# Image tokens of a fusion transformer: block-diagonal matmuls over strided columns replaced by 64x64 quadrant matmuls over a phase-ordered image, and the text load moved to ScalarE's queue

**Trace summary.** One profiled execution on the slowest core, in us unless ns is written; L12 is line 12 of the kernel. 1 busy time (PEld: TensorE's weight loads), 2 busy tenths in 40 slices (PEclk: granted clock), 3 DMA queues, 4 the chain that ended last, 5 costly groups with the idle time before them and its releaser, 6 DMA issues. The chain is left out here.

```text
span 2526.4 us, 51717 instructions
## 1 busy us (share of the span) xinstructions
PE 2250.3 (89%) x21154; PEld 1155.9 (46%) x21154; DVE 1751.1 (69%) x2174; ACT 1264.0 (50%) x2369; POOL 198.9 (8%) x229
## 2 busy tenths in 40 slices
PE   7979999999998599988885899998849999999999
PEld 3336666666664232225651666665513333333333
DVE  0047777777773646765987888887477777777777
ACT  0165555555555344436347788888523333333333
POOL 0001111111110000000110111110000000000000
PEclk9979999999999799999998999999669999999999
DMA  9000000000000000000000000000010000000000
GB/s 271 0 1 2 2 2 2 2 2 2 2 2 1 1 1 1 1 1 1 3 2 1 2 2 2 2 2 2 1 39 8 5 8 9 9 8 9 5 8 13
DMA packets 12989, 27.62 MB, mean 11 GB/s; under 512 B 7764, under 2 KB 10836, under 8 KB 11604
## 3 DMA queue, kind: packets, MB, share of 16 engines
q1 hardware_dynamic: 8928, 20.65, 2.5%
q10 hardware_dynamic: 3828, 3.67, 0.6%
HBM read 19.53 MB, written 4.78 MB: 10 GB/s over the span
## 5 line engine op out<-in xcount | busy, mean ns | idle before, releaser
L1252 ACT ACTIVATE e_silu<-banks 128x984 f32<-128x984 f32 (+3 forms) x209 | 207.1, 991 | 429.1 <-PE banks L1190 427.4
L1279 DVE TENSOR_TENSOR e_prod<-banks,e_silu 128x984 f32<-128x984 f32 (+3 forms) x209 | 247.1, 1182 | 140.7 <-ACT e_silu L1252 132.2
L823 DVE TENSOR_TENSOR a_sc<-banks,const 128x1168 f32<-128x1168 f32 x128 | 175.5, 1371 | 150.2 <-PE banks L670 150.2
L1283 DVE TENSOR_TENSOR e_hg<-banks,e_prod 128x984 f32<-128x984 f32 (+3 forms) x209 | 247.0, 1182 | 7.2
L1190 PE MATMUL banks<-normed,e_w 64*128 64x492 f32 (+2 forms) x836 | 228.8, 624 | 0.0
L1215 PE MATMUL banks<-e_hg,e_w 128*64 128x492 f32 (+2 forms) x836 | 218.3, 601 | 0.7 <-DVE e_hg L1283 0.7
L1195 PE MATMUL banks<-normed,e_w 64*128 64x492 f32 (+2 forms) x836 | 207.8, 574 | 0.3 <-DVE e_prod L1279 0.3
L1652 ACT ACTIVATE s_pr<-s_pr,s_mx 128x128 f32<-128x128 f32 x512 | 156.7, 393 | 18.4 <-DVE s_mx L1713 18.4
L683 PE MATMUL banks<-a_sc,a_xt 128*64 128x292 f32 x1024 | 155.1, 423 | 0.8 <-ACT a_gs L764 0.8
L747 ACT ACTIVATE a_relu<-banks 128x584 f32<-128x584 f32 x128 | 84.1, 657 | 108.0 <-PE banks L639 105.1
L764 ACT COPY a_gs<-banks 128x584 f32<-128x584 f32 x128 | 83.8, 655 | 96.4 <-PE banks L688 96.4
(11 more groups left out here) (235 smaller groups left out, 4161.5 us busy)
## 6 DMA issues: line engine op xcount, KB each, us to landing
image<-in_x SPq DMA_DIRECT2D x4, 2048.0 KB, 16.6
out_h<-resid SPq DMA_DIRECT2D x18, 246.0 KB, 2.0
resid<-in_txt SPq DMA_DIRECT2D x1, 4096.0 KB, 39.5
spare<-in_const ACTq DMA_DIRECT2D x1, 1417.0 KB
e_w<-in_w SPq DMA_DIRECT2D x4, 340.0 KB, 5.5
w_tok<-in_wtok SPq DMA_DIRECT2D x2, 400.0 KB, 6.2
c_raw_pick<-in_const SPq DMA_DIRECT2D x1, 704.0 KB, 8.2
const<-in_const ACTq DMA_DIRECT2D x1, 701.0 KB
```

Source lines behind the costliest of these rows:

```text
L823: nc.vector.tensor_tensor(sc[:, ring, :, :], psum[:, SCB:SCB + 4, 0:W], table("causal")[:, 0:W].unsqueeze(1).broadcast_to([128, 4, W]), AL ...
L1252: nc.scalar.activation(silu[0:n, :, 0:w], psum[0:n, AB:AB + 2, 0:w], ACT.Silu).then_inc(s["silu"].sem, 1)
L1279: nc.vector.tensor_tensor(prod[0:n, :, 0:w], psum[0:n, BB:BB + 2, 0:w], silu[0:n, :, 0:w], ALU.mult).then_inc(s["product"].sem, 1)
L1283: nc.vector.tensor_tensor(hg[0:n, at % RING, :, 0:w], psum[0:n, SPB:SPB + 2, 0:w], prod[0:n, :, 0:w], ALU.mult).then_inc(s["gated"].sem, 1)
```

**Starting point.**

- time, median of 3 runs: 2526.44 us (2517.84 to 2536.79)
- profiled execution: time: 2528.22 us
- profiled execution: span: 2526.4 us
- PE, DVE, ACT busy over the span: 2250.3, 1751.1, 1264.0 us
- first matmul of the tokenizer, last one's end: 16.6 us, 117.3 us
- GpSimd's memset of the weight's tile: 2.8 us
- GELU of one group and half, 64x144, 16 in all: 386 ns each
- loads of the first block, all queues: 17.10 MB, over by about 60 us
- granted clock of TensorE, 0 to 120 us; 120 to 140; 160 to 180: 1.00; 0.91; 0.50

**Reference program.**

```python
def tok(x, weight, bias):            # x [128, 1, 128, 128], weight [64*25, 64]
    PH, PW, SH, SW = 64, 25, 64, 12  # patches 64 rows x 25 columns, steps of 64 and 12
    rows = arange(2)[:, None] * SH + arange(PH)[None, :]
    cols = arange(9)[:, None] * SW + arange(PW)[None, :]
    p = unfold(x, rows, cols).reshape(B, 2 * 9, 64 * 25)
    return gelu(p @ weight + bias)   # 18 image tokens of 64 channels for each sample

h = tok(x, weight, bias)
h = concatenate([h, txt], axis=1)    # with 128 text tokens: [128, 146, 64]
h = h + linear_attention(layernorm(h))
h = h + experts(layernorm(h))        # 6 experts, top 2
h = h + time_mixing(layernorm(h))
h = h + softmax_attention_and_experts(h)
```

**Patch.** The image is laid out in HBM as [row, group, column, sample], its columns sorted by their remainder modulo 12, so that the 9 columns of a tap lie beside each other and a moving operand is 288 contiguous values. The samples of a group are ordered even ones first within each column. The weight is no longer block diagonal: each half of the partitions holds it once, 64 wide, and nothing has to be zeroed. Two groups are done at once: for each tap, four 64x64 matmuls, one for each half of the rows and each of the two groups, each on its own quadrant of TensorE. The GELU reads the halves from where they now lie, with the sample running fastest. SyncE loads the weight and the image at once; the text is issued on ScalarE's queue behind the small loads. The part `pick1` of the constants (704 KB) is no longer loaded here, where nothing read it.

```diff
+COLUMN_ORDER = [SW * n + phase for phase in range(SW) for n in range(-(-IMG // SW)) if SW * n + phase < IMG]
...
-            image = sbuf(ctx, "image", [128, B, IMG])
-            w_tok = sbuf(ctx, "w_tok", [128, PW, 128])
+            image = sbuf(ctx, "image", [128, GROUPS, IMG, GB])
+            w_tok = sbuf(ctx, "w_tok", [128, PW, D])
...
-            spare = sbuf(ctx, "spare", [128, CONSTS.shape[1] - keep_w])
+            spare = sbuf(ctx, "spare", [128, SPANS["pick1"][0] - keep_w])
...
-                    sp.wait_ge(zeroed, 1)
                     for h in range(2):
-                        sp.dma_start(w_tok[D * h:D * h + D, :, D * h:D * h + D], ap["wtok"]).then_inc(tok_w_in, 16)
+                        sp.dma_start(w_tok[D * h:D * h + D, :, :], ap["wtok"]).then_inc(tok_w_in, 16)
                     for g in range(GROUPS):
-                        sp.dma_start(image[:, g * GB:(g + 1) * GB, :], ap["x"][:, g * GB:(g + 1) * GB, :]).then_inc(image_in[g], 16)
-                    stream = resid[:, :].rearrange("c (p t) -> c p t", t=T)
-                    sp.dma_start(stream[:, :, TOK:T], ap["txt"]).then_inc(text_in, 16)
+                        sp.dma_start(image[:, g, :, :], ap["x"][:, g, :, :]).then_inc(image_in[g], 16)
                     sp.wait_ge(text_in, 16)
...
-                    nc.gpsimd.memset(w_tok[:, :, :], 0.0).then_inc(zeroed, 1)
-                    nc.gpsimd.memset(ln_eps, LN_EPS)
+                    nc.gpsimd.memset(ln_eps, LN_EPS).then_inc(zeroed, 1)
...
                     for dst, src in small:
                         act.dma_start(dst, src).then_inc(small_in, 16)
+                    stream = resid[:, :].rearrange("c (p t) -> c p t", t=T)
+                    act.dma_start(stream[:, :, TOK:T], ap["txt"]).then_inc(text_in, 16)
                     act.wait_ge(small_in, SMALL)
-                    stream = resid[:, :].rearrange("c (p t) -> c p t", t=T)
                     for g in range(GROUPS):
-                        act.wait_ge(tokens, g + 1)
-                        got = bank[g][:, 0:GB * NW].rearrange("c (p two w) -> c p two w", two=2, w=NW)
+                        act.wait_ge(tokens, g // 2 + 1)
                         for r in range(NH):
+                            rows = slice(D * (r ^ g % 2), D * (r ^ g % 2) + D)
+                            got = bank[g // 2 * 2 + r][rows, 0:GB * NW].rearrange("c (w two p) -> c p two w", two=2, w=NW)
                             for odd in range(2):
                                 nc.scalar.activation(
                                     stream[D * odd:D * odd + D, g * GB // 2:(g + 1) * GB // 2, r * NW:r * NW + NW],
-                                    got[D * r:D * r + D, :, odd, :], ACT.Gelu,
-                                    bias=b_tok[D * r:D * r + D, :],
+                                    got[:, :, odd, :], ACT.Gelu, bias=b_tok[rows, :],
                                 ).then_inc(gelu_done, 1)
...
-                    for g in range(GROUPS):
+                    for g in range(0, GROUPS, 2):
                         pe.wait_ge(image_in[g], 16)
+                        pe.wait_ge(image_in[g + 1], 16)
                         for j in range(PW):
-                            mm = nc.tensor.matmul(
-                                bank[g][:, 0:GB * NW], w_tok[:, j, :],
-                                image[:, g * GB:(g + 1) * GB, j:j + SW * (NW - 1) + 1:SW],
-                                start=(j == 0), stop=(j == PW - 1))
+                            at = COLUMN_ORDER.index(j % SW) + j // SW
+                            for r in range(NH):
+                                rows = slice(D * r, D * r + D)
+                                for k in range(2):
+                                    to = slice(D * (r ^ k), D * (r ^ k) + D)
+                                    mm = nc.tensor.matmul(
+                                        bank[g + r][to, 0:GB * NW], w_tok[rows, j, :],
+                                        image[rows, g + k, at:at + NW, :].rearrange("c w b -> c (w b)"),
+                                        start=(j == 0), stop=(j == PW - 1))
                         mm.then_inc(tokens, 1)
...
+    GB = min(32, B)
-        "x": c(x[:, 0].transpose(1, 0, 2)),
+        "x": c(x[:, 0].reshape(B // GB, GB // 2, 2, IMG, IMG)[..., COLUMN_ORDER].transpose(3, 0, 4, 2, 1)
+               .reshape(IMG, B // GB, IMG, GB)),
```

More of the change, by code:

```diff
@@ L283, in load_small @@
                 small.extend([
-                    (const[:, :], ap["const"][:, 0:keep_w]), (spare[:, :], ap["const"][:, keep_w:]),
+                    (const[:, :], ap["const"][:, 0:keep_w]), (spare[:, :], ap["const"][:, keep_w:SPANS["pick1"][0]]),
                     (raw_vt[:, :, :], ap["wvt"]), (raw_o[:, :, :], ap["wo0"]),
```

**Effect.** New time over old: 0.9775, so faster.

| | before | after |
|---|---|---|
| time, median | 2527.43 us (2517.84 to 2536.79) | 2475.5 us (2470.23 to 2479.38) |
| ratio, 95% interval | | 0.9775 (0.9752 to 0.9797) |
| profiled execution: time, span | 2528.22, 2526.4 us | 2475.18, 2473.4 us |
| tokenizer's matmuls, first start to last end | 16.6 to 117.3 us | 17.5 to 43.7 us |
| ScalarE issues loads until | 53.2 us | 41.9 us |

With the text back on SyncE's queue, two of the four executions, the profiled one among them, were slower as a whole, so that comparison rests on the two others, and of its trace only the first 65 us are read.

The account below looks back on a forecast made before the run. Until 117 us the tokenizer's matmuls were taken to bound the kernel, with loading the limit after the change. 2526.4 - 52 (earlier norm pass) + 1.6 (idle TensorE's clock) = 2476 us, between 2456 and 2497 us.

Parts of the forecast that it names:

- The stride: Tokenizer's matmuls: a record of 288 strided columns takes 0.50 us, one of 288 contiguous columns about 0.24 us.
- The overlap of quadrants: Tokenizer's matmuls: 400 records need 24 to 35 us if all four quadrants overlap, 60 us if only two do.
- Loading as the new limit: First block's end: text issued at about 50 us, landed at about 66; norm pass at 69 instead of 120.67 us.
- The clock: Before the first norm pass: TensorE idles and may get a lower clock there, giving back 1 to 2 us.

**Why the prediction was right in its number and off in some of its steps.**

**The cause of the gain.** The kernel gained what its first block lost in length: the norm pass behind it starts at 61.87 us instead of 120.67, 58.8 us earlier, and nothing after it got faster: in two executions with an equally long last norm pass the starts of the last stage differ by 1873.4 - 1815.0 = 58.4 us. The block was bound by the tokenizer's matmuls, 100.6 us for 200 records. Two independent halvings took them to 26.1 us, after which the text's load ended the block: contiguous columns in place of every twelfth (with only the layout changed the matmuls took 50.2 us and the kernel 2479.8 us), and four 64x64 tiles at work at once in place of a half-empty 128x128 (with the changed kernel put back to strided columns, 50.5 us and 2487.6 us). Either of them alone gives most of the gain. With the quadrants in place, the layout brought the norm pass forward by 11.5 us more. With the layout in place, the rest of the change brought it from 70.13 to 61.87 us, and that is not the quadrants' doing alone: the small loads landed at 61.8 us there and the GELUs ran without a gap from then on, so the loads had to come sooner too. They did, by the text's move, a memset of 2.8 us that fell away and 704 KB of constants no longer loaded; with only the text moved in the kernel before they landed at 49.4 us, with all of it at 46.6. The shares of the memset and of the 704 KB were not measured apart.

**The stride: right.** The prediction gave a record of contiguous columns half the time of a strided one, 0.24 us against 0.50. With the layout alone changed a record took 0.251 us instead of 0.503. The Trainium skill, "SBUF — State Buffer", section "Specifications (TRN2)", gives SBUF lines of 16 bytes and says that full bandwidth needs at least two hits in a line. A step of 12 floats is 48 bytes, so each line would be hit once. The measured factor of two agrees with that; the lines themselves no run shows.

**The overlap of quadrants: right.** The forecast was 24 to 35 us for the 400 records if all four quadrants overlap; 26.1 were measured. The 24 is four streams at 0.24 us a record; the 35 was given no working. The matmuls of attention, 64 wide and 0.151 us apart for 292 columns, had shown only an overlap of two. The Trainium skill, "TensorEngine Tiling (Array Packing)", section "Tiling Modes", lists 64x64 as four tiles and says that different tiles can load weights and multiply in parallel. The trace agrees: with the quadrants and strided columns, one record came every 126 ns, against one every 503 ns for the strided 128x128 tile, so four ran in the time of one.

**Loading as the new limit: right in kind, 7 us off.** The prediction had the small loads in at 59 us, the text issued at 50, landed at 66, and the norm pass at 69 us; the small loads were in at 46.6, the text was issued at 41.2 and landed at 60.0, and the norm pass came at 61.87. The step that failed is the time at which ScalarE is through with issuing: the old 53.2 us, less a memset, was carried over as if it were ScalarE's own cost. Some 9 us of it were the text itself, on the other queue: with the text moved and nothing else, ScalarE was through at 43.9 us; with it put back in the changed kernel, at 51.5. A second miss went the other way and was smaller: the text took 18.8 us from issue to landing instead of the forecast 15.5. The rate was not the reason (271 GB/s was assumed, 268 measured from 41.2 to 60 us). The bytes were: 5.03 MB were moved in that time and not 4.2, as some 0.8 MB, in the main the last small loads, were still on their way when the text was issued; 5.03 MB at 271 GB/s would be 18.6 us. That the text is what the block waits for was shown by leaving its load out: the norm pass then started at 55.27 us and the kernel took 2472.0 us beside 2477.2.

**The text's move: 2.7 us at the block's end, and nothing that the times show.** In the kernel before, moved alone, it left the time where it was (ratio 1.0011, 0.9992 to 1.003), as the matmuls ended the block. In the changed kernel it brings the small loads forward by 9.7 us (46.6 against 56.3), but the block then waits for the text itself, so the norm pass comes only 2.7 us sooner (61.87 against 64.53), less than the times resolve.

**The clock: small where it was looked for, large where it was not.** The prediction added 1.6 us for a TensorE that idles ahead of the norm pass and may get a lower clock there. The granted clock was indeed 0.50 from 50 to 62 us, and the first four matmul records took 3.59 us instead of 2.60. But they took 3.62 us in the kernel before with only the text moved, too, where TensorE had idled for 2.8 us and not for 14.6, and the pass as a whole has the same length (61.9 to 100.9 us against 120.7 to 159.7). So a cost of the longer idle time is not shown. The profiled pair lost 6 us much later, in the last norm pass, where TensorE was all but full at a granted clock of 0.50 in one execution and 0.58 in the other. A further execution of the same changed kernel had 0.59 there and a span of 2468.1 us. That difference comes and goes in the changed kernel, by the traces; that it does in the kernel before is likely from its times (some near 2526, some near 2535 us) but was not traced. What decides it stays open.

**Why the number fitted.** The forecast was 2476, and 2475.5 were measured. That closeness is luck: two misses of about 7 us cancelled. The block ended 7 us earlier than forecast. But the forecast started from an execution of the kernel before with the shorter last norm pass (51.3 us), while most timed executions of the changed kernel, judged by their times, have the longer one (57.5 us in the profiled execution). Compared like with like the gain is 58 us, not the forecast 50.

**What to carry to other kernels.**

When a matmul's record is longer than its columns need beside another of the same kernel, look at the step of its moving operand before its tiles: a layout in HBM that makes the columns neighbours cost nothing on the chip here (with the layout alone changed the first matmul started at 16.4 us instead of 16.6). Before two improvements of the same stage are added up, ask which wait ends next: here, once either was made, the loads left room for 8 to 11 us more, and the small loads had to come sooner for it. When times of one kernel lie in two groups, compare executions of the same group, stage by stage, before a few microseconds are put down to a change.

**What the runs showed of the hardware.**

- Issuing time depends on the other queue. The same small loads kept ScalarE's queue busy until 43.9 us with the text behind them and until 53.2 us with the text on SyncE's queue; in the changed kernel until 41.9 and 51.5 us. In the kernel before, single issues took 0.6 us at first and up to 4.4 us while the image and the text streamed beside them. The Trainium skill, "DMA: Bandwidth & Descriptors", section "Issuing engines are not separate DMA queues", says that DMAs issued from different engines run on the same 16 DMA engines and interleave, and that issuing from several at once saves only the time on the sequencer, which is usually small beside the transfer. The first half agrees with the 9 to 10 us above. The second does not hold here: many tiny loads took some 40 us to issue, while the DMA engines were 30% busy from 31 to 38 us.
- Two strided streams read from the same 64 partitions side by side, each at the rate that it has alone: four records of four quadrants in 0.50 us, where one strided 128x128 record takes 0.503 us.
- TensorE can be full for 40 us and still be granted 0.50 of its clock, the lower of its two levels: from 1732 to 1772 us after the change, in a pass ahead of which its busy time fell from 8.0 to 3.6 us in 10 (1681 to 1721 us). The same fall, from 7.7 to 3.5 us, came ahead of a clock of 0.59 in the other execution, so it does not tell the two apart.
